# Expert weight splits, two first layers and the first gate between the last attention slots, and the gate biases by one contiguous load

**Profiler page.** The page is one execution under the profiler, slowest core; times in us unless marked ns, Lnnn a source line. Parts: engine busy times, 40 slices in busy tenths (PEclk is TensorE's granted clock), DMA queues, the critical chain, the costliest instruction groups (busy, mean ns, idle before and its releaser), DMA issues.

```text
span 1365.8 us, 26980 instructions
## 1 busy us (share of the span) xinstructions
PE 1318.9 (97%) x6874; PEld 982.5 (72%) x6874; DVE 1039.5 (76%) x2938; ACT 1029.5 (75%) x2374; POOL 652.5 (48%) x891
## 2 busy tenths in 40 slices
PE   6969999999999999996999999999999999999998
PEld 4646666666666666654788888788887888888887
DVE  6848879787878888876777777777777777777776
ACT  5747777767777777774787888788887888887886
POOL 5646766677677667665333323233333333333332
PEclk9989999999999999998999999999999999999999
DMA  6523333333333333331111121111111110211011
GB/s 152 170 86 112 114 124 108 110 122 112 119 108 118 113 108 123 117 116 49 60 32 62 34 68 45 59 38 54 54 55 42 53 60 33 70 39 63 31 62 47
DMA packets 84029, 110.80 MB, mean 81 GB/s; under 512 B 18853, under 2 KB 57306, under 8 KB 83930
## 3 DMA queue, kind: packets, MB, share of 16 engines
q1 hardware_dynamic: 83786, 109.41, 24.7%
q10 hardware_dynamic: 144, 0.39, 0.1%
HBM read 73.86 MB, written 35.91 MB: 80 GB/s over the span
## 4 chain that ended last, share of the span: by engine, by line
PE 84%; DVE 5%; issue 4%; POOL 2%; DMA 2%; ACT 1%; SPq 1%; DVEq 0%; POOLq 0%; ACTq 0%
PE bank L546 10%; PE bank L521 9%; PE bank L649 8%; PE bank L651 8%; PE bank L666 8%; PE bank L650 8%; PE bank L665 8%; PE bank L664 8%; PE bank L562 5%; PE bank L465 4%; PE bank L467 4%; PE bank L466 4%; POOL prob L1263 2%; DMA prob_blocks<-blocks 1%; DVE norm L945 1%
## 5 line engine op out<-in xcount | busy, mean ns | idle before, releaser
L1101 DVE TENSOR_TENSOR hid_lo<-bank,hid_hi 128x512 fp32r<-128x512 f32 x512 | 344.4, 688 | 162.4 <-ACT hid_hi L824 158.4
L819 ACT ACTIVATE bank<-bank,biasT 128x512 f32<-128x512 f32 x512 | 342.4, 670 | 112.6 <-PE bank L651 109.6
L1327 POOL TENSOR_TENSOR cur<-cur,share 128x512 f32<-128x512 f32 x127 | 164.3, 1294 | 488.0 <-DVE share L1109 477.5
L1263 POOL TENSOR_SCALAR prob<-prob,rinv 128x256 f32<-128x256 f32 (+3 forms) x512 | 262.4, 536 | 181.8 <-DVE rinv L927 181.8
L763 ACT ACTIVATE prob<-neg_s,negmax 128x256 f32<-128x256 f32 (+3 forms) x512 | 281.5, 552 | 48.2 <-DVE negmax L902 47.7
L902 DVE CUSTOM_DVE_ANT_0 neg_s<-bank,mask 128x256 f32<-128x256 f32 (+3 forms) x512 | 220.1, 487 | 100.3 <-PE bank L521 95.4
L824 ACT CAST hid_hi<-bank 128x512 fp32r<-128x512 f32 x512 | 295.5, 614 | 0.0
L649 PE MATMUL bank<-cur_hi,w_hi 128*128 128x512 f32 x512 | 202.7, 396 | 4.8 <-DVE hid_lo L1101 4.2
L651 PE MATMUL bank<-cur_hi,w_lo 128*128 128x512 f32 x512 | 201.2, 393 | 0.0
L650 PE MATMUL bank<-cur_lo,w_hi 128*128 128x512 f32 x512 | 201.0, 393 | 0.0
L666 PE MATMUL bank<-hid_hi,w_lo 128*128 128x512 f32 x508 | 197.8, 389 | 0.0
(11 more groups left out here) (151 smaller groups left out, 1980.2 us busy)
## 6 DMA issues: line engine op xcount, KB each, us to landing
prob_blocks<-blocks SPq DMA_DIRECT2D x64, 512.0 KB, 2.6
pt<-prob_blocks SPq DMA_DIRECT2D x256, 128.0 KB, 2.9
cwb<-expert_weights SPq DMA_DIRECT2D x128, 256.0 KB, 3.7
expert_weights<-cwT SPq DMA_DIRECT2D x128, 2.0 KB
out_x<-x_sb SPq DMA_DIRECT2D x7, 256.0 KB, 2.4
w_raw<-in_L_ffn_W SPq DMA_DIRECT2D x1, 1024.0 KB, 5.6
prob<-in_L_attn_Q_w SPq DMA_DIRECT2D x1, 512.0 KB, 5.6
prob<-in_L_attn_K_w SPq DMA_DIRECT2D x1, 512.0 KB, 7.3
```

The lines of the kernel that those rows point to most:

```text
L819: nc.scalar.activation(ps[c][:, :], ps[c][:, :], ACT.Gelu_apprx_tanh, bias=biasT[:, b1:b1 + 1]).then_inc(act_hid, 1)
L1101: nc.vector.tensor_tensor(hid_lo[n % 2][:, c, :], ps[c][:, :], hid_hi[n % 2][:, c, :].bitcast(F32), ALU.subtract).then_inc(dve_lo, 1)
L1263: last = nc.gpsimd.tensor_scalar(prob[:, head, w], prob[:, head, w], rinv[:, head, i:i + 1], 1.0, ALU.mult, ALU.mult)
```

**Timings so far.**

| | us |
|---|---|
| median of 3 runs | 1371.06 |
| the profiled execution's own time | 1367.77 |
| its span | 1365.8 |
| PE busy in the span | 1318.9 (97%) |
| DVE / ACT / POOL busy in the span | 1039.5 / 1029.5 / 652.5 |
| PE busy from 200 to 600 (attention), of 400 | 398.01 |
| PE busy from 700 to 1300 (experts), of 600 | 599.09 |
| PE busy from 70 to 90 (row 0, slots 3 and 4), of 20 | 7.68 |
| PE busy from 610 to 650 (from attention to experts), of 40 | 26.50 |
| granted clock at 70 to 80, 80 to 90, 90 to 100 | 0.95, 0.50, 0.87 |
| granted clock at 630 to 640, 640 to 650 | 0.77, 0.72 |

**Task.**

```python
mod = (silu(c) @ wmod).reshape(8, 6, 1, 128)
sa, ca, ga, sb, cb, gb = (mod[:, i] for i in range(6))
...
h = layernorm(x) * (1 + ca) + sa
x = x + ga * attention(h)            # fp32, 16 heads, scores -> softmax -> values -> O_w
h = layernorm(x) * (1 + cb) + sb
x = x + gb * experts(h)

def experts(cur):
    for r in range(4):
        logits = cur @ Wg[r] + bg[r]
        vals, idx = top_k(logits, 2)
        w = softmax(vals)
        cw = sum(one_hot(idx, 4) * w[..., None], axis=1)
        hmid = gelu(einsum('nh,ehf->enf', cur, W1) + b1)
        y = einsum('enf,efh->enh', hmid, W2) + b2
        cur = cur + einsum('ne,enh->nh', cw, y)
    return cur
```

**Patch.** The gate's biases are loaded once, as one run of 16 values for each partition, and are broadcast over the four token tiles when they are added; before, four loads wrote four copies, each in runs of four values. `h_hi` and `h_lo` move to tiles that live throughout and serve as `cur_hi[0]` and `cur_lo[0]` too. ScalarE rounds `cur_hi[0]` and the weights of experts 0 and 1 inside attention step (B-1, 6), ahead of that step's `attended`; VectorE's and GpSimd's low parts follow around step (B-1, 7). TensorE computes `hidden(0, 0)` ahead of step (B-1, 7), and the first gate and `hidden(1, 0)` ahead of step (B, 0). The gelus, roundings and low parts of these two units are interleaved with the last `turned` and `attended`. The loops then leave out what has been done.

```diff
-        bg_sb = sb(whole, "bg_sb", [P, R, TILES, E])
+        bg_sb = sb(whole, "bg_sb", [P, R, E])
...
-                    for t in range(TILES):
-                        sp.dma_start(bg_sb[:, :, t, :], bg_d.partition_broadcast(P)).then_inc(ld_ffn, 16)
+                    sp.dma_start(bg_sb[:, :, :], bg_d.partition_broadcast(P)).then_inc(ld_ffn, 16)
...
+                if isinstance(q, int) and q == 0:
+                    sp.wait_ge(pe_pv, B * PAIRS)
                 for e in range(E):
                     sp.dma_start(cwb[k][:, e, :], cw_dram[k, e].partition_broadcast(P)).then_inc(cw_in[k][e], 16)
...
@@ TensorE
-                    if opening and n == 0:
-                        pe.wait_ge(act_att, B * PAIRS)
-                        gate(0, r, q)
...
-                    hidden(n, q)
-
-                    if opening and n == 1:
-                        project(B - 1, PAIRS - 1)
+                    if not (opening and n < 2):
+                        hidden(n, q)
+
...
+                    if opening and n == 1:
+                        project(B - 1, PAIRS - 1)
...
+            for s in range(PAIRS - 1):
+                step(B - 1, s)
+            pe.wait_ge(dve_min, B * PAIRS * 8)
+            hidden(0, 0)
+            step(B - 1, PAIRS - 1)
+            pe.wait_ge(dve_pt, B * PAIRS * 2)
+            gate(0, 0, 0)
+            hidden(1, 0)
+            step(B, 0)
+            pe.wait_ge(act_att, B * PAIRS)
             loops(pe, body)
...
@@ ScalarE
+                    if part == "values" and isinstance(b, int) and (b, s) == (B - 1, PAIRS - 2):
+                        expert_highs()
                     if part == "values" and there(weighted(b, s)[0]):
                         attended(*weighted(b, s))
...
+            def expert_highs():
+
+                act.wait_ge(pe_item["k"], B * PAIRS)
+                act.wait_ge(pe_item["v"], B * 2 * TILES)
+                act.wait_ge(dve_item["h2"], 1)
+                nc.scalar.copy(cur_hi[0][:, :], cur_all[:, 0:S]).then_inc(act_chi, 1)
+                for e in ACT_SPLITS:
+                    nc.scalar.copy(w1_hi[:, e, :], w1_raw[:, e * F:(e + 1) * F]).then_inc(ffn_act_whi, 1)
+                for e in ACT_SPLITS:
+                    w = slice(e * FC * D, (e + 1) * FC * D)
+                    nc.scalar.copy(w2_hi[:, e, :, :], w2_raw[:, w].rearrange("p (c d) -> p c d", d=D)).then_inc(ffn_act_whi, 1)
...
+            for s in range(PAIRS - 1):
+                step(B - 1, s)
+            gelu(0, 0, 0)
+            gelu(0, 0, 1)
+            turned(B - 1, PAIRS - 1)
+            act.wait_ge(pe_t, B * PAIRS * 3)
+            act.wait_ge(dve_blocks, B * PAIRS)
+            high(0, 0, 0)
+            gelu(0, 0, 2)
+            high(0, 0, 1)
+            gelu(0, 0, 3)
+            high(0, 0, 2)
+            high(0, 0, 3)
+            attended(B - 1, PAIRS - 2)
+            gelu(1, 0, 0)
...
+            high(1, 0, 3)
+            attended(B - 1, PAIRS - 1)
+            gate_tanh(1, 0)
             load(0, 0)
...
@@ VectorE
-                                            bg_sb[:, bass.ds(r, 1), :, :].rearrange("p r t e -> p (r t) e"), ALU.add).then_inc(dve_gate, 1)
+                                            bg_sb[:, bass.ds(r, 1), :].to_broadcast([P, TILES, E]), ALU.add).then_inc(dve_gate, 1)
...
+            turn_blocks(B - 1, PAIRS - 1)
+            dve.wait_ge(pe_pv, B * PAIRS - PAIRS // 2)
+            for i, e in enumerate(ACT_SPLITS):
+                dve.wait_ge(ffn_act_whi, len(ACT_SPLITS) + i + 1)
+                w = slice(e * FC * D, (e + 1) * FC * D)
+                nc.vector.tensor_tensor(w2_lo[:, e, :, :], w2_raw[:, w].rearrange("p (c d) -> p c d", d=D),
+                                        w2_hi[:, e, :, :].bitcast(F32), ALU.subtract).then_inc(ffn_dve_wlo, 1)
+            for g in (1, 2):
+                turned(B - 1, PAIRS - 1, g)
+            for c in range(FC):
+                low(0, 0, c)
             dve.wait_ge(f_const, 2)
+            dve.wait_ge(blocks_out, B * PAIRS * 16)
             nc.vector.memset(cw2[:, :], 0.0).then_inc(dve_waited, 1)
+            for part in range(6):
+                gates(0, 0, 0, part)
+            dve.wait_ge(pe_pv, B * PAIRS)
+            low(1, 0, 0)
+            weights(1, 0)
+            for c in range(1, FC):
+                low(1, 0, c)
             loops(dve, body)
...
@@ GpSimd
+            for s in range(PAIRS):
+                step(B - 1, s)
+            pool.wait_ge(ld_ffn, 16 * 4)
+            pool.wait_ge(pe_item["k"], B * PAIRS)
+            pool.wait_ge(pe_item["v"], B * 2 * TILES)
+            pool.wait_ge(pe_pv, B * PAIRS - PAIRS // 2)
+            split_first(0)
+            split_second(0)
+            split_first(1)
+            step(B, 0)
+            split_second(1)
+            step(B, 1)
             pool.wait_ge(dve_item["h2"], 2)
             split_cur(1, 0, cur_all[:, S:2 * S])
```

More of the change, by code:

```diff
@@ L138, in adaln_block @@
         att_lo = [sb(whole, f"att_lo{i}", [P, S], F32R) for i in range(2)]
+        h_hi = sb(whole, "h_hi", [P, S], F32R)
+        h_lo = sb(whole, "h_lo", [P, S], F32R)
         bn2 = sb(whole, "bn2", [P, TILES, 6])
@@ L158, in adaln_block @@
             h_f = gated
-            h_hi = sb(ctx, "h_hi", [P, S], F32R)
-            h_lo = sb(ctx, "h_lo", [P, S], F32R)
             norm1 = sb(ctx, "norm1", [P, TILES * D])
@@ L290, in adaln_block @@
             cur = [sb(ctx, f"cur{k}", [P, S]) for k in range(ROWS)]
-            cur_hi = [sb(ctx, f"cur_hi{k}", [P, S], F32R) for k in range(ROWS)]
-            cur_lo = [sb(ctx, f"cur_lo{k}", [P, S], F32R) for k in range(ROWS)]
+            cur_hi = [h_hi, sb(ctx, "cur_hi1", [P, S], F32R)]
+            cur_lo = [h_lo, sb(ctx, "cur_lo1", [P, S], F32R)]
             hid_hi = [sb(ctx, f"hid_hi{i}", [P, FC, S], F32R) for i in range(2)]
@@ L622, in _ @@
                     step(b, s)
-            for s in range(PAIRS):
-                step(B - 1, s)
-            step(B, 0)
             def gate(k, r, q):
@@ L701, in body @@
                         expert(LAST, q - 1)
+                    if opening and n == 1:
+                        project(B - 1, PAIRS - 1)
                     if opening and n == 4:
                         turn_normal("h2", B - 1, ps[7])
-            pe.wait_ge(ld_ffn, 16 * (3 + TILES))
+            pe.wait_ge(ld_ffn, 16 * 4)
+            for s in range(PAIRS - 1):
[8 more added lines that the diff above has]
+            pe.wait_ge(act_att, B * PAIRS)
             loops(pe, body)
@@ L798, in _ @@
                 step(0, s)
-            act.wait_ge(ld_ffn, 16 * (3 + TILES))
+            act.wait_ge(ld_ffn, 16 * 4)
             act.wait_ge(pool_wg, 1)
@@ L845, in body @@
             def body(pb, r, q, first, last):
-                for n in range(UNITS):
+                for n in range(2 if first and not there(pb - 1) else 0, UNITS):
                     if n % E == 1:
@@ L864, in body @@
                         load(0, pb + 1)
-            load(0, 0)
[L867 to L873, removed]
+            for s in range(PAIRS - 1):
[13 more added lines that the diff above has]
+            gelu(1, 0, 0)
+            gelu(1, 0, 1)
+            high(1, 0, 0)
+            gelu(1, 0, 2)
+            high(1, 0, 1)
+            gelu(1, 0, 3)
+            high(1, 0, 2)
+            high(1, 0, 3)
+            attended(B - 1, PAIRS - 1)
+            gate_tanh(1, 0)
+            load(0, 0)
             load(1, 0)
@@ L1144, in body @@
                 for n in range(UNITS):
[L1145 to L1149, removed]
+                    if opening and n < 2:
+                        if n == 1:
+                            gate_attention(B - 1)
+                        continue
                     if n % E == 1:
@@ L1180, in body @@
                         shares_behind(n, q, opening)
-                    if opening and n == 1:
-                        gate_attention(B - 1)
                     if opening and n == 2:
@@ L1191, in body @@
                         modulate2(B - 1, ps[7])
-            dve.wait_ge(pe_pv, B * PAIRS)
+            for s in range(PAIRS - 1):
+                step(B - 1, s)
+            dve.wait_ge(ld_ffn, 16 * 4)
             dve.wait_ge(act_chi, 1)
@@ L1309, in _ @@
                     step(b, s)
[L1310 to L1313, removed]
             def split_cur(k, q, src):
@@ L1367, in round_weights, with split_first, split_second @@
                 nc.gpsimd.tensor_copy(wg_now[:, :], wg_all[:, bass.ds(r, 1), :].rearrange("p r x -> p (r x)")).then_inc(pool_wg, 1)
+            def split_first(i):
+                w = slice(POOL_SPLITS[i] * F, (POOL_SPLITS[i] + 1) * F)
+                split_weights(w1_raw[:, w], w1_hi[:, POOL_SPLITS[i], :], w1_lo[:, POOL_SPLITS[i], :], 2 * i + 1)
+            def split_second(i):
+                w = slice(POOL_SPLITS[i] * F, (POOL_SPLITS[i] + 1) * F)
+                split_weights(w2_raw[:, w], w2_hi[:, POOL_SPLITS[i], :, :].rearrange("p c d -> p (c d)"),
```

(5 more changed lines are left out.)

**Predicted.** It took TensorE as busy throughout both long stages, so only its two standstills could give time: 14.8 us at row 0 plus 13.8 us at the passage, 28.6 us less, 1342.5 us, 8 in 10 between 1335 and 1351.

**Outcome.** Faster: a run takes 1.8% less time than it did.

The changed kernel takes 1345.22 us, the median of 4 runs (1344.88 to 1346.90); the kernel before takes 1370.93 us in its 4 runs. The ratio is 0.982, with a 95% interval of 0.981 to 0.983: 25.7 us faster. The profiled executions took 1344.88 and 1367.77 us, so between the two traces there are 22.9 us of span to explain (1365.8 to 1342.9).

A forecast was written before the change was run, and what follows sets the result against it.

The forecast's parts named there:

- The bias load: Slots 3 and 4 of row 0: TensorE's wait for pt goes almost wholly, the half clock too; 14.8 us saved.
- The passage: From attention's last values to the experts' first second layer: 19.2 us, less 0.9 that stays and 4.5 of delays; 13.8 us saved.
- What delays attention's last values: Table load, gelus and roundings on ScalarE ahead of attended(6) delay the last values through GpSimd's split and project(6): 3.5 us.
- That nothing is lost behind the passage: In the stages behind, which run at TensorE's pace, what is saved reaches the end undiminished; no loss term.
- The microsecond given to VectorE's low parts: Ahead of the passage, low parts on VectorE cost about another 1 us, counted within the 4.5 subtracted.

The follow-up runs named there:

- with tiles of their own: The changed kernel with cur_hi[0] and cur_lo[0] in separate tiles at the top of the tiles' addresses, h_hi and h_lo serving attention alone: 1348.5 us, ratio 0.984.

**Why the prediction was nearly right in its sum, and where a step failed.**

The prediction was 28.6 us less, 1342.5 us; measured were 25.7 us less, 1345.2 us. The main cause of the gain is that two standstills of TensorE are gone, 14.9 us at the bias load and 13.8 us at the passage to the experts. The main cause of what is missing is a new loss of 5.8 us in the experts, from where two tiles came to lie. That the sum came so near is in part luck, as the last paragraph of this section shows.

- *The bias load, forecast 14.8 us: right, 14.9.* With four broadcast loads in runs of 16 bytes TensorE waited 12.3 us for the turned probabilities (`pt`) and came back at half clock (granted clock 0.50), where sixteen matmuls took 4.53 us instead of 2.38. With the one load the wait is 0.6 us. The kernel before with the one bias load and nothing else took 1354.6 us, against 1369.7 on the same chip. The cause is the number of runs: four loads landed in 19.3 us at the latest with 2048 runs of 16 bytes and in 5.3 us with 512 runs of 64, at the same number of loads and bytes. The runs of 16 and of 64 bytes started at the same pace, one every 9.4 to 10.0 ns. The Trainium skill, "DMA: Bandwidth & Descriptors", section "Why small descriptors are slow (HBM only)", gives each packet a fixed overhead beside its bytes; the trace agrees in direction. The gate's weights, 512 runs of 16 bytes from as many places, landed in 3.0 us and started one every 2.3 ns, while the first of the four bias loads, 512 runs too but from one place, took 7.9; that the repeated source makes a run dear is therefore likely, but wasn't tried by itself.

- *The passage, forecast 13.8 us: right in size, 13.8 (28.75 us of lead at the second gate less 14.9).* TensorE's first second layer of the experts starts 0.8 us behind attention's last values, 19.2 before; the clock from 610 us on stays at 1.00, where it was 0.77 and 0.72.

- *What delays attention's last values, forecast 3.5 us through the gelus and roundings put on ScalarE: the size was right by luck (3.8 us), the cause was another.* Against the lead of 14.9 us, ScalarE reads out the second last pair's values (`attended`) 1.4 us later than before, but ScalarE was free: it waited 0.48 us for TensorE there. The 1.4 us arose a slot earlier on GpSimd, where two scalings of probabilities took 982 and 1529 ns in place of 481 and 586 while VectorE computed low parts beside them; it was so in all six kernels with this work, though none left the low parts out. GpSimd's split of that pair starts 3.7 us later: its input was ready at 607.5, and it stood behind three splits of experts' weights until 610.1. So some 2.3 us are GpSimd's order, which the prediction passed over; this is read from the trace, and no run tried another order. The microsecond given to VectorE's low parts was 0.8 us of waiting for ScalarE's last `attended`, and their larger price was likely the 1.4 us on GpSimd.

- *That nothing is lost behind the passage, since the experts run at TensorE's pace: wrong, and this is the step that the sum failed on.* TensorE is busy nearly all the time there (639.3 us of 640), but its pace changed. The moving operands of row 0, the ones that are streamed past the loaded weights, now lie in `h_hi` and `h_lo`, which start on a multiple of 64 bytes, while the weights start 32 bytes past one, and these matmuls come every 233.6 ns instead of 226.7. From the second of the 32 gates to the last this makes 680.43 us out of 674.62. With the two tiles moved by 32 bytes, and nothing else but 64 bytes of shift behind them, the stage takes 674.48 us again; with all tiles of the experts on multiples of 64 it takes 674.46, and that kernel took 1338.5 us. With only the weights of the first layers moved, row 1 became the slow one (232.6 ns). The diff shows the move of the two tiles, and the prediction gave it no term.

The Trainium skill, "TensorE: Matmul & The Clock Gate", section "Step-by-step: what each phase is for", says that loading the next tile's weights "doesn't steal SBUF read bandwidth from the running matmul". Here the pace of the matmuls does go with where the weights start against the moving operand, by 3%; whether the two reads are what meets, no run here shows. The Trainium skill, "SBUF — State Buffer", section "Operand start alignment", allows an fp32 operand any multiple of 4 bytes and says that this is about legality, not speed; between two such places the kernels here differ by that 3%.

Of the 25.7 us, 14.9 + 13.8 - 5.8 = 22.9 us are the whole difference of the two traced spans, 1365.8 and 1342.9. The other 2.8 us are spread between executions: the one of the kernel before that was traced took 1367.77 us, below the lowest of its timed runs (1369.43). The two gains, 28.7 us together, were forecast well; then two errors offset each other in part: the loss of 5.8 us had no term, and the 2.8 us that the timed runs gained beyond the traces had none either.

**What to carry to other kernels.**

A queue that carries the transfers of the critical loop should get no load made of thousands of short runs from one place: here 32 KB of such runs cost 15 us, and the same biases in 128 runs left a wait of 0.6 us. When a tile moves or takes over another one's job, compare the start addresses modulo 64 of the operands that meet in a matmul (offsets of 0 and 32 were tried here); a mismatch shows as no wait at all, only as a slightly longer mean in the groups by operand. Work that is moved into gaps can delay a short link of the chain in two ways that a look at one engine misses: it stands ahead of it on the engine's own queue (2.3 us on GpSimd here), or it slows another engine's work beside it (1.4 us on GpSimd from VectorE's). Look at each engine's order, and at the durations of what runs beside the moved work.

**What was new about the hardware.**

- The experts' fp32r matmuls of 128x512 whose moving operand and weights start at different offsets from a multiple of 64 bytes (0 against 32, either way round) come every 233 to 235 ns (232.6 in the kernel with moved weights); with equal offsets, 0 and 0 or 32 and 32, every 226.7 ns.
- Where the moving operand's offset changes from 0 to 32 or back between two units of twelve matmuls, the first ones of a unit are slow even with equal offsets: means of 229 to 230 ns over the unit (seen in the changed kernel, with tiles of their own, and with the first weights moved).
- Two of GpSimd's scalings of probabilities ran beside VectorE's subtractions of the low parts and took 982 and 1529 ns; in the five other kernels with the moved work the same two took 985 to 988 and 1531 to 1536. All others behind 100 us, in all eight kernels, took at most 714.
- A load's time to landing went with its runs where one place is read again and again: 2.7 us with 128 runs, 5.3 us for the last of four loads with 512 in all, 19.3 us with 2048. The runs started one every 9.4 to 10.0 ns, at 16 bytes as at 64; 512 runs of 16 bytes from as many places started one every 2.3 ns in the kernel before.
